# y as four 64x64 quarters in two PSUM banks, with split weights made three tiles ahead and read back from DRAM

### Which function is being tuned?

```python
H, P, N, G, K, CS = (64, 64, 128, 8, 4, 32)      # heads, head size, state, groups, taps, chunk
proj = input_states @ in_proj_w.T                 # gate 4096, hidden 4096, B and C 1024 each, dt 64
yc = conv_general_dilated(xc, conv_w, ...)        # 4 taps along the tokens, channel by channel
h_BC = silu(yc + conv_b)
Gm = einsum('bcihn,bcjhn->bcijh', C_c, B_c)       # within a chunk of 32 tokens
M = Gm * transpose(L, (0, 2, 3, 4, 1))
Yd = einsum('bcijh,bcjhp->bcihp', M, hid_c)
Yoff = einsum('bclhn,bchpn->bclhp', C_c, state) * transpose(Sd_out, ...)
y = Yd + Yoff + D_res
yg = y * silu(gate)
var = mean(yg * yg, axis=-1, keepdims=True)
return (norm_w * (yg * rsqrt(var + EPS))) @ out_proj_w.T
```

### What does the change do?

y is made by 64x64 matrices in place of 128x128: for each 128 tokens and head one product takes the first 64 rows (two chunks) and one the last 64, so that the four of them use the four quarters of the array; the two row halves write to two banks, bank 3 and bank 4, and the product with the gate reads both. The matrices in `mb` are half as wide. The split weights lie in four slots instead of two, are made three tiles ahead, after the product with the gate, and each tile is stored to DRAM in its float16 form; in the second half it is read back into the space of the float32 ring, and neither GpSimd nor VectorE splits again. The segment sums exchange banks 4 and 5 and wait for the gated product before they write bank 4. The waits ahead of y stand before the last matmul of the output projection. The diff, cut to its core:

```diff
-        bank = [ctx.enter_context(nc.psum_tensor(f"bank{i}", [P, 512], F32)) for i in range(8)]
+        bank = [ctx.enter_context(nc.psum_tensor(f"bank{i}", [P, 512], F32)) for i in range(3)]
+        y_pair = ctx.enter_context(nc.psum_tensor("bank34", [P, 2, 512], F32))
+        bank += [y_pair[:, i, :] for i in range(2)]
+        bank += [ctx.enter_context(nc.psum_tensor(f"bank{i}", [P, 512], F32)) for i in range(5, 8)]
...
+        wread = wring[:, :, :, :, :].rearrange("p s a k c -> p (s a k c)").bitcast(F16)\
+            .rearrange("p (s i a k c) -> p s i a k c", s=4, i=2, a=2, k=KE)
...
-        mb = carve(2 * HT * 4 * P).rearrange("p (s t h i) -> p s t h i", s=2, t=HT, h=4)
+        mb = carve(2 * HT * 4 * HD).rearrange("p (s t h i) -> p s t h i", s=2, t=HT, h=4)
+        at[0] += 4 * HALF
...
+        wslot = [wt16[:, i, :, :, :, :] for i in range(2)]
+        wslot += [area[:, at[0] - i * HALF:at[0] - (i - 1) * HALF].bitcast(F16)
+                  .rearrange("p (i a k c) -> p i a k c", i=2, a=2, k=KE) for i in (4, 3)]
...
+        stored = [sem(f"stored{i}") for i in range(4)]
+        read_back = [sem(f"read_back{i}") for i in range(4)]
...
-                    sp_.wait_ge(pool_const, (5, 14)[n])
+                    sp_.wait_ge(pool_const, 5)
...
-                    sp_.dma_start(mb[32 * r:32 * r + 32, q, :, :, 32 * r:32 * r + 32], mc[q][32 * r:32 * r + 32, :, :, :])\
+                    sp_.dma_start(mb[32 * r:32 * r + 32, q, :, :, 32 * (r % 2):32 * (r % 2) + 32], mc[q][32 * r:32 * r + 32, :, :, :])\
                         .then_inc(placed[q], 16)
...
-            for half in range(2):
-                def tiles(j):
-                    for s in range(4):
-                        if s % 2 == 0 and not (isinstance(j, int) and j == 0):
-                            place(2 * j + (s // 2 + half * (CT // 2) - 2), s // 2)
-                        sp_.wait_ge(wl_ready, 4 * j + (s + half * CT + GROUPS - 3))
-                        sp_.dma_start(wring[:, s, 0, :, :], win_dram[:, :, bass.ds(j * (4 * P) + (INTER + s * P), P)]).then_inc(w_in[s], 16)
-                        sp_.dma_start(wring[:, s, 1, :, :], win_dram[:, :, bass.ds(j * (4 * P) + s * P, P)]).then_inc(w_in[s], 16)
-
-                first = 0
-                if half == 0:
-                    tiles(0)
-                    tiles(1)
-                    first = 2
-                with sp_.Fori(first, NJ) as j:
-                    tiles(j)
+            def keep(c, slot):
+
+                sp_.dma_start(kept[bass.ds(c, 1), :, :].rearrange("c p w -> p (c w)"),
+                              wslot[slot].rearrange("p i a k c -> p (i a k c)")).then_inc(stored[slot], 16)
+
+            def first_half(j):
+                for s in range(4):
+                    if s % 2 == 0 and not (isinstance(j, int) and j == 0):
+                        place(2 * j + (s // 2 - 2), s // 2)
+                    sp_.wait_ge(wl_ready, 4 * j + (s + GROUPS - 3))
+                    if not (isinstance(j, int) and j == 0):
+                        keep(4 * j + (s - 4), s)
+                    sp_.dma_start(wring[:, s, 0, :, :], win_dram[:, :, bass.ds(j * (4 * P) + (INTER + s * P), P)]).then_inc(w_in[s], 16)
+                    sp_.dma_start(wring[:, s, 1, :, :], win_dram[:, :, bass.ds(j * (4 * P) + s * P, P)]).then_inc(w_in[s], 16)
+
+            def second_half(j):
+                for s in range(4):
+                    if s % 2 == 0:
+                        place(2 * j + (s // 2 + CT // 2 - 2), s // 2)
+                    if isinstance(j, int) and j == 0:
+                        sp_.wait_ge(wl_ready, CT + s + GROUPS - 3)
+                        keep(CT + s - 4, s)
+                        if s == 3:
+                            for i in range(4):
+                                sp_.wait_ge(stored[i], 16 * (CT // 4))
+                    else:
+                        sp_.wait_ge(gate_done, 4 * j + (s + CT - 3))
+                    sp_.dma_start(wread[:, s, :, :, :, :].rearrange("p i a k c -> p (i a k c)"),
+                                  kept[bass.ds(4 * j + s, 1), :, :].rearrange("c p w -> p (c w)")).then_inc(read_back[s], 16)
+
+            first_half(0)
+            first_half(1)
+            with sp_.Fori(2, NJ) as j:
+                first_half(j)
+            second_half(0)
+            with sp_.Fori(1, NJ) as j:
+                second_half(j)
...
-            pool.memset(mb[:, 0, :, :, :], 0.0).then_inc(pool_const, 1)
+            pool.memset(mb[:, :, :, :, :], 0.0).then_inc(pool_const, 1)
...
-                pool.tensor_tensor(wt16[:, slot, 0, :, :, :].rearrange("p a k c -> p (a k c)"),
+                pool.tensor_tensor(wslot[slot][:, 0, :, :, :].rearrange("p a k c -> p (a k c)"),
...
+
+            def third_tile_ahead(j, s):
+                if not isinstance(j, int) or 4 * j + s > 0:
+                    pool.wait_ge(gate_done, 4 * j + s)
+                    pool.wait_ge(stored[(s + 3) % 4], 16 * j + 16 * ((s + 3) // 4))
+                hi_part((s + 3) % 4, (s + 3) % 4, 32 * (j + (s + 3) // 4 + 3))
+
             pool.wait_ge(bc_silu, 4 * GROUPS)
-            pool.memset(mb[:, 1, :, :, :], 0.0).then_inc(pool_const, 1)
-
-            def tile_after_next(half, j, s):
-                pool.wait_ge(gate_done, 4 * j + s + half * CT + 1)
-                hi_part((s + 2) % 4, s % 2, 32 * (j + (s + 2) // 4 + half * NJ + 3))
+            hi_part(2, 2, 32 * 3)
...
-                        tile_after_next(half, j, 2 * q)
+                        if half == 0 and not (last and blk == 1 and q == 1):
+                            third_tile_ahead(j, 2 * q)
                     if not (isinstance(n, int) and n == 0):
                         h = half - (isinstance(j, int) and j == 0 and q == 0)
                         add_square(h, 2 * n - 2, 0)
                         add_square(h, 2 * n - 1, 1)
-                    if build_next:
-                        tile_after_next(half, j, 2 * q + 1)
+                    if half == 0 and not (last and blk == 1):
+                        third_tile_ahead(j, 2 * q + 1)
...
-                                   bank[4 + w % 2][:, :].rearrange("p (i t h) -> p t h i", i=4, t=HT), ACT.Exp).then_inc(exp_done, 1)
+                                   bank[5 - w % 2][:, :].rearrange("p (i t h) -> p t h i", i=4, t=HT), ACT.Exp).then_inc(exp_done, 1)
...
-                dve.scalar_tensor_tensor(wt16[:, slot, 1, :, :, :].rearrange("p a k c -> p (a k c)"),
+                dve.scalar_tensor_tensor(wslot[slot][:, 1, :, :, :].rearrange("p a k c -> p (a k c)"),
                                          wring[:, raw_slot, :, :, :].rearrange("p a k c -> p (a k c)"), W_SCALE,
-                                         wt16[:, slot, 0, :, :, :].rearrange("p a k c -> p (a k c)"),
+                                         wslot[slot][:, 0, :, :, :].rearrange("p a k c -> p (a k c)"),
                                          ALU.mult, ALU.subtract).then_inc(wl_ready, 1)
 
...
-                dve.tensor_tensor(yg[s % 2], bank[3][:, :], sg[s % 2], ALU.mult).then_inc(yg_ready, 1)
+                by_half = "p (t r i) -> p t r i"
+                dve.tensor_tensor(yg[s % 2].rearrange(by_half, t=HT, r=2),
+                                  y_pair[:, :, 0:HALF // 2].rearrange("p r (t i) -> p t r i", t=HT),
+                                  sg[s % 2].rearrange(by_half, t=HT, r=2), ALU.mult).then_inc(yg_ready, 1)
 
             hidden_conv(0, 0)
+            lo_part(2, 2, GROUPS + 2)
...
-                    split_next = not (last and s >= 2 and half == 1)
-                    if split_next and s % 2 == 1:
-                        lo_part(s % 2, (s + 2) % 4, n + 2 + GROUPS)
                     transposed(n, s)
                     if not (over and half == 1):
                         hidden_conv(0 if over else c + 1, n + 1)
-                    if split_next and s % 2 == 0:
-                        lo_part(s % 2, (s + 2) % 4, n + 2 + GROUPS)
                     gated(n, s)
+                    if half == 0 and not (last and s >= 1):
+                        lo_part((s + 3) % 4, (s + 3) % 4, n + 3 + GROUPS)
                     if half == 1 and isinstance(j, int) and c == 0:
                         keep_sums(0)
...
-            def segments(blk_no):
+            def segments(blk_no, n=None):
...
+                    if n is not None and w == 1:
+                        pe.wait_ge(yg_ready, n + 1)
                     if m >= 2:
                         pe.wait_ge(exp_done, m - 1)
                     for i in range(4):
-                        dst = bank[4 + w % 2][:, i * P:(i + 1) * P].rearrange("p (t h) -> p t h", t=HT)
+                        dst = bank[5 - w % 2][:, i * P:(i + 1) * P].rearrange("p (t h) -> p t h", t=HT)
...
-                product(bank[i][:, :], lambda part, k: wt16[:, s % 2, part, i, k, :], x_cols(half * HALF, HALF)).then_inc(done, 1)
+                w = wread[:, s % 4, :, :, :, :] if half else wslot[s % 4]
```

(45 more changed lines are left out.)

### Where does the old version spend its time?

One profiled execution on the slowest core, in us unless ns is written; L12 is line 12 of the kernel. 1 busy time (PEld: TensorE's weight loads), 2 busy tenths in 40 slices (PEclk: granted clock), 3 DMA queues, 4 the chain that ended last, 5 costly groups with the idle time before them and its releaser, 6 DMA issues.

```text
span 808.2 us, 15638 instructions
## 1 busy us (share of the span) xinstructions
PE 714.2 (88%) x5791; PEld 469.7 (58%) x5791; DVE 569.0 (70%) x875; ACT 350.1 (43%) x599; POOL 401.3 (50%) x327
## 2 busy tenths in 40 slices
PE   2368998799999999999999999998576999999997
PEld 2154554476666756667666666666354666666654
DVE  5987776437777387774777777775855669687686
ACT  1258886363343534435533434343432425243231
POOL 1535777736776376773767667762001304114050
PEclk9779999799999999999999999999587999999998
DMA  6921100313333123332233233221200000000000
GB/s 211 359 81 27 28 27 2 68 39 66 71 65 60 40 66 66 65 71 49 53 66 72 63 62 77 67 52 54 104 1 0 2 1 2 14 1 2 14 2 26
DMA packets 120122, 44.34 MB, mean 55 GB/s; under 512 B 72832, under 2 KB 118144, under 8 KB 119808
## 3 DMA queue, kind: packets, MB, share of 16 engines
q1 hardware_dynamic: 120064, 43.53, 21.8%
HBM read 34.08 MB, written 1.05 MB: 43 GB/s over the span
## 4 chain that ended last, share of the span: by engine, by line
PE 67%; DVE 14%; POOL 9%; issue 5%; ACT 2%; SPq 1%; DMA 1%; DVEq 0%; POOLq 0%; ACTq 0%
PE bank L1261 29%; PE bank L1421 12%; PE bank L1408 8%; POOL area L473 4%; PE bank L1540 3%; PE bank L1393 3%; PE bank L1521 2%; DVE area L963 2%; DVE wt L849 2%; PE bank L1488 2%; PE bank L1288 2%; PE bank L1504 2%; POOL wt L427 2%; POOL big L497 2%; DVE area L1143 2%
## 5 line engine op out<-in xcount | busy, mean ns | idle before, releaser
L1261 PE MATMUL bank<-xh,wt 128*128 128x512 f16 x640 | 211.4, 385 | 5.4 <-DVE area L963 3.6
L963 DVE SCALAR_TENSOR_TENSOR area<-bank,conv_w_sb,area 128x510 f32<-128x510 f32 (+2 forms) x256 | 189.7, 744 | 31.8 <-ACT area L638 9.3
L427 POOL TENSOR_TENSOR wt<-wring,w_scale 128x512 f16<-128x512 f32 x72 | 76.3, 1061 | 112.3 <-PE bank L1261 96.3
L1261 PE MATMUL bank<-xl,wt 128*128 128x512 f16 x320 | 122.5, 383 | 0.0
L1421 PE MATMUL bank<-big,area 128*128 128x256 f32 (+1 forms) x512 | 121.2, 380 | 0.8 <-DVE area L1009 0.8
L1261 PEld LDWEIGHTS bank<-xh,wt 128*128 128x128 f16 x640 | 62.7, 98 | 94.0 <-issue 26.5
L849 DVE SCALAR_TENSOR_TENSOR wt<-wring,wt 128x512 f16<-128x512 f32 x72 | 79.6, 1106 | 43.5 <-POOL wt L427 43.5
L478 POOL TENSOR_TENSOR ssq<-ssq,area 128x512 f32<-128x512 f32 x64 | 82.6, 1291 | 44.2 <-ACT area L697 44.2
L996 DVE COPY area<-bank 128x512 f32<-128x512 f32 x64 | 43.8, 685 | 80.2 <-PE bank L1393 80.2
L1421 PEld LDWEIGHTS bank<-big,area 128*128 128x128 f32 x512 | 92.4, 190 | 11.2 <-DVE area L1009 1.0
L691 ACT ACTIVATE area<-area 128x512 f32<-128x512 f32 x64 | 40.3, 630 | 131.2 <-DVE area L963 131.2
(11 more groups left out here) (214 smaller groups left out, 1269.8 us busy)
## 6 DMA issues: line engine op xcount, KB each, us to landing
wring<-w_in_dram SPq DMA_DIRECT2D x144, 128.0 KB, 2.3
area<-area SPq DMA_DIRECT2D x128, 64.0 KB, 2.3
big<-w_out_dram SPq DMA_DIRECT2D x1, 4096.0 KB, 21.5
x_sb<-x_dram SPq DMA_DIRECT2D x2, 512.0 KB, 4.5
window<-window_dram SPq DMA_DIRECT2D x1, 1024.0 KB, 8.2
reached<-reached_dram SPq DMA_DIRECT2D x1, 1024.0 KB, 9.9
big<-w_gate_dram SPq DMA_DIRECT2D x1, 1024.0 KB, 5.0
big<-w_up_dram SPq DMA_DIRECT2D x1, 1024.0 KB, 7.9
```

The costliest lines, as they stand in the source:

```text
L427: pool.tensor_tensor(wt16[:, slot, 0, :, :, :].rearrange("p a k c -> p (a k c)"), wring[:, raw_slot, :, :, :].rearrange("p a k c -> p (a k ...
L963: ins = dve.scalar_tensor_tensor(d[:, :, k:SEQ], s[:, :, 0:SEQ - k], w(TAPS - 1 - k), d[:, :, k:SEQ], ALU.mult, ALU.add)
L1261: last = pe.matmul(dst, left(a, k), right(b, k), start=(k == 0 and i == 0), stop=(k == KE - 1 and i == 2))
```

### What were the times without the change?

| | us |
|---|---|
| time, median of 3 runs (lowest to highest) | 803.97 (803.06 to 808.12) |
| profiled execution: its own time | 810.07 |
| profiled execution: its span | 808.2 |
| TensorE busy | 714.2 (88% of the span) |
| VectorE busy | 569.0 (70%) |
| GpSimd busy | 401.3 (50%) |
| ScalarE busy | 350.1 (43%) |
| chain that ended last: TensorE, VectorE, GpSimd | 67%, 14%, 9% |

### What was expected?

The prediction took TensorE to set the pace where the change acts. Its terms: 804 us, minus 23 for the y products, plus 1.5 for the segment sums, gives 782 us, expected within 768 to 797 us.

### What happened to the run time?

Run time went down by 3.9%.

| | before | after |
|---|---|---|
| time, median (lowest to highest), us | 806.05 (803.06 to 809.41) | 776.82 (775.37 to 778.21) |
| ratio of the times, 95% interval | | 0.961 (0.9575 to 0.9646) |
| span of the profiled execution, us | 808.2 | 774.5 |
| TensorE, VectorE, GpSimd busy, us | 714.2, 569.0, 401.3 | 682.8, 531.3, 366.9 |
| written to DRAM, MB | 1.05 | 9.44 |

A forecast was written before the change was run, and what follows sets the result against it.

The forecast's parts named there:

- TensorE sets the pace: Tile stage: TensorE is busy 205.84 of 210 us and 128.00 of 128 us, one tile following the other every 5.89 us.
- The y products fall from 1.03 to 0.67 us a tile: y products in each tile: 32 quarter-array instructions replace 16 of 64 ns, saving 0.36 us for each of 64 tiles, 23 us.
- The 21 ns an instruction: Cost of one y instruction: 16 ns if two row halves work at once, 32 ns if not; 21 taken for weight loads.
- A tile could shrink to 5.1 us: Bank 0, last convolution taps to next projection: slack 0.77 us, so the loop binds at 5.1 us, not at 5.5 us.
- The split weights made three tiles ahead and read back: Weight splitting, with read back in the second half: takes work off VectorE and GpSimd that is not on the path; counted nothing.
- The segment sums give back 1.5 us: Segment sums share bank 4 with y and wait for the gated product: about 0.5 us in three places, 1.5 us lost.

### Why was the prediction right in its sum and wrong about what is on the path?

The main cause of the 29 us: TensorE was busy nearly all the time in the tile stage, and its y products fell from 1.03 to 0.62 us for each of 64 tiles, 26 us. But that gain can be had in full only together with the four slots for the split weights. With y in quarters alone and two slots the kernel took 790.0 us (13 us of gain against 803.4 in the same comparison); with four slots besides, and no read back, 777.3 us, 13 us more. These medians carry some us of scatter (787 to 797 us for the first), but the trace agrees: with two slots 26 tiles took 6.06 instead of 5.49 us, 15 us in all. The slots and the read back without the quarters brought 2 us (801.4).

Point by point:

- The forecast said that TensorE sets the pace. Right but for 0.05 us a tile: it was busy for 128.00 of 128.00 us in a stretch of before and for 71.30 of 71.30 after, at a granted clock of 1.00, but before, some tiles took 5.93 to 6.04 us where its own work was 5.89.
- The y products fall from 1.03 to 0.67 us a tile, 23 us. Nearly: it was 0.62 us, 26 us. The 21 ns an instruction behind it was a choice between two bounds, 16 and 32 ns; it was 19. The two row halves do work at once: with the same products in another order, all of one row half and then all of the other, y took 0.90 us and the kernel 792.5 us (one run). By the Trainium skill, page TensorEngine Tiling (Array Packing), Key Properties, different tiles of the array can load weights and multiply in parallel; the trace agrees, with 19 ns from one instruction to the next where the row halves alternate and 28 ns where they come in turn.
- A tile could shrink to 5.1 us before bank 0 is free too late, since the last tap of the convolution ended 0.77 us before the hidden projection. This held in the kernels with four slots, at 5.49 us, and only there. The 0.77 us were read from one tile of the better kind, and even there the projection also needs a low part, which ended at 412.55 us, 0.17 before it started (412.72). In the other kind VectorE first made a low part, the copy stood behind it, and the last tap ended 0.08 us before the projection (406.76 to 406.84).
- The split weights made three tiles ahead and read back take work off VectorE and GpSimd that is not on the path, so they count nothing. This step failed. It is true of the read back: without it the kernel took 777.3 us against 776.8. It is false of the slots. With two, tile n+2 is split in between the gate projection of tile n, which frees the slot, and its own hidden projection. In the trace of before, high part, low part, copy and convolution filled this stretch (401.0 to 406.84 us) almost to TensorE's own 5.89 us, and in the next tile the low part left 0.17 us. In the kernel with the quarters and two slots the projection started 0.13 us after the end of the low part (428.50 to 428.63), so 0.04 of the 0.17 us was to spare. VectorE's busy share (75%) does not show this. A pace faster by 0.40 us took it away: the projection came 0.36 us late, the copy cost another 0.22 us, and every second tile took 6.06 us.
- The segment sums give back 1.5 us, 0.5 us in each of three places, a term for which no row was named. They did not. The extra wait for the gated product appeared once, for 0.47 us, and the three stretches that hold them (y to y) fell from 45.7 us in sum to 42.0; of these 3.7 us, 1.3 us are the shorter tile work in them, and 2.0 us come from the second group, which ran in part at half the clock before (see below).
- Not counted: 0.05 us a tile of waits that the two slots had caused before as well, 3 us in all. With four slots and y as before, every tile away from the segment sums took 5.89 us.

The forecast was a gain of 21.5 us, and 29.2 us were measured: 3 us too little for y, 3 us for the small waits, and 1.5 us for a loss that did not come. (The time itself lies only 5 us under the forecast of 782, since before took 806.05 us in this comparison and 803.97 in the one that the forecast started from.) That the slots were thought to be worth nothing did no harm to the sum only because the change had them, which is luck; whoever had left them out for that reason would have lost half of the gain.

The rows of before on which this rests (L427 is the high part, L849 the low part, L996 the copy, L963 a tap; the row at 406.81 is the weight load of the hidden projection, the row at 411.87 the low part of the next tile):

```profile
401.12 1.04 POOL L427 TENSOR_TENSOR wt<-wring,w_scale 128x512 f16<-128x512 f32 x1 [1.27 <-PE bank L1261]
...
402.19 1.52 DVE L849 SCALAR_TENSOR_TENSOR wt<-wring,wt 128x512 f16<-128x512 f32 x1 [0.78 <-POOL wt L427]
...
403.63 0.68 DVE L996 COPY area<-bank 128x512 f32<-128x512 f32 x1
...
405.13 1.63 DVE L963 SCALAR_TENSOR_TENSOR area<-bank,conv_w_sb,area 128x508 f32<-128x508 f32 x2 [0.16 <-DVE area L963]
...
406.81 0.10 PEld L1261 LDWEIGHTS bank<-xh,wt 128*128 128x128 f16 x1 [0.31 <-DVE area L963]
...
411.87 0.68 DVE L849 SCALAR_TENSOR_TENSOR wt<-wring,wt 128x512 f16<-128x512 f32 x1
```

### What carries over to other kernels?

When the engine that sets the pace gets faster, look for the chain with the least slack, not for the busiest other engine: from the moment that frees a buffer to the use of what is made in it. Measure its length in the trace of before and compare it with the new pace. If it is longer, a buffer more that moves the work a tile ahead can be worth as much as the speed-up, though it is worth next to nothing by itself (here 2 us alone, 13 us beside the quarters). Where an instruction waits for several things, look at the last of them, not at the one that comes to mind: here the low part, 0.60 us behind the last tap. Taking work off an engine that has time to spare (here the store and read back) brought nothing.

### What did the runs show of the hardware?

Order decides how much the quarters of the array bring: with alternating row halves 32 instructions of 64x64 took 0.62 us, with all of one row half first 0.90 us.

At the start of the tile stage TensorE ran at half of the clock for some us in every kernel here (148 to 157 us before, after waits of 3.47 and 3.58 us). Later in the stage of the kernel before, the clock fell once. In one group of segment sums it stood for 1.97 us, waiting for ScalarE, and then ran at half again (0.50, the 1.2 GHz level) for 3.4 us. Line and window of the kernel before:

```profile
270.20 0.34 PE L1288 MATMUL bank<-area,window 128*128 128x128 bf16 x3 [1.97 <-ACT s L625]
```

```profile
270.40:273.80 3.40, 3.40 (x36) 3.40 (x34) 0.00 (x0) 0.96 (x3) 0.00 (x0) 0.50 0.15 24
```

After the change the same group has two shorter waits, 0.47 us for the gated product and 0.90 us for ScalarE, and the granted clock stays at 1.00:

```profile
259.10 0.34 PE L1327 MATMUL bank<-area,window 128*128 128x128 bf16 x3 [0.47 <-DVE area L1046]
...
261.07 0.34 PE L1327 MATMUL bank<-area,window 128*128 128x128 bf16 x3 [0.90 <-ACT s L661]
```

```profile
257.50:266.40 8.90, 7.53 (x138) 7.13 (x129) 2.90 (x4) 5.98 (x9) 2.49 (x3) 1.00 0.44 102
```

The Trainium skill, page TensorE: Matmul & The Clock Gate, Part 1, says that the gate gives either the half or the full clock, the half after idleness; the 0.50 and 1.00 agree. The waits of 1.17 and 1.32 us in the two other groups of the kernel before did not lower the clock, and in the traces of the changed kernel and of the six others in this document it stayed at 1.00 through all three groups, with no single wait above 1.26 us. Each kernel has one trace, so whether the short waits kept it up, or chance, is open; 3.4 us at half the clock cost 1.7 us, so it would be under 2 us of the 29.
